# Attention and routed experts on one core: the row shifts are turned on VectorE in 32 by 32 blocks, and a few steps are given other places

## The chip, the cores and the metric

The kernel runs on one core of a Trainium2 chip. The metric is device microseconds of one launch, the median of the runs shown. The engines are called by the profile's names: PE is TensorE, DVE is VectorE, ACT is ScalarE, POOL is GpSimd and SP is SyncE, which here only issues transfers.

## The reference

One transformer layer over 4 batches of 1024 tokens, 128 wide. What matters here:

```python
x = x + layernorm(attention(layernorm(x)))   # 16 heads of 8; a relative position bias on the scores
x = x + layernorm(moe(layernorm(x)))         # 64 experts, 8 per token, picked from 4 of 8 groups; one shared expert

scores = einsum('bhqd,bhkd->bhqk', q, k) * scale
attn = softmax(scores + bias[q - k], axis=-1)
out = einsum('bhqk,bhkd->bhqd', attn, v)
```

The softmax needs the maximum of each row of scores. The routing ranks the tokens of each expert, keeps 128 per expert and adds their weighted outputs.

## The kernel before

**The stages.** `project_tokens` normalises and projects the tokens, `attend_and_route` does the attention and, chunk by chunk, the routing, `run_experts` and `finish` do the rest. The change lies in `attend_and_route` and the holder of its buffers, `Stacks`.

**Units, steps and slots.** The attention is cut into 32 units: batch, then half of the queries (512), then group of 4 heads (`unit_of`). A unit n has 32 steps j. In a step PE computes the transposed scores of 128 keys by 512 queries into one of the three banks `st_bank` (`scores_t`, L1646), and ACT takes their exponential into `probs` (L1550). After every fourth step PE multiplies a tile of four heads with the values into `pv_bank` (`times_values`, L1655, eight tiles of eight records per unit). Its last tile is done in the next unit's step 3; then ACT copies `pv_bank` to `unit_out` at step `J_UOUT` (L1485), and the next unit's first tile, at step 7, waits for that copy. Ahead of all this, in 16 slots per unit, PE computes the scores the other way round (`row_scores`, L307) and DVE reduces them to row maxima (`row_max`, L318 and L324). These slots run some 26 slots ahead, one in every second step, in two buffers `s_pair`; PE can't write a slot before DVE is through with the one two slots earlier.

**The shift.** The negated maximum of each row enters the scores as two more rows of the matrix product. POOL splits the 128 by 16 maxima in two bf16 parts (`split_shift`, L1300 and L1302, at its tile 3). At step `MTURN` PE turns the 128 by 32 tile with an identity (`turn_shift`, L1666), in a bank of the same ring of three; ACT copies it out (`shift_copy`, L1478); SP issues four transfers, each of which puts eight rows of 256 bytes into one row of the group's `q_stack` (`put_shift`, L858). The next unit's first `scores_t` waits for them on `shift_in`.

**The ring and the routing.** `st_bank` is handed out in an order written down by `ring_places`: steps, shifts and the PE jobs of routing. A chunk c of 512 tokens is done when its four units are; its routing is spread over the next four units by the table `EVEN` (for the last chunk but one by `TIGHT`), whose entries are (unit within the four, step or POOL tile). I call these four units u0 to u3. In u0 the sums of the softmax are inverted (DVE, step 14, L965), spread by eight SP transfers (L886), multiplied in by POOL (L1316) and projected by PE at step 28 (`project`, L1672). In u2 and u3 come the routing's DVE steps; in u3 PE ranks the tokens (`ranks`, L1698) after POOL's `choose` (L1382), ACT copies the ranks, POOL makes keys from them (`slots`), DVE takes the largest (`largest_keys`), and POOL scatters the rows to the table (L1411), one per tile, 31 tiles later. What is left of the scatters, and the last chunk's, follow after the units on POOL.

**SP's order in a unit**: the transfers that move `unit_out` (`move_out`), in u0 the eight that spread the reciprocals, then `put_shift` of the next unit, then in some units the load of the next batch's group (L245 and, last, L250), then clearing of tables.

Of the kernel before, what the change touches and what calls it, by code (L numbers as in the profile page):

```python
# [17 lines left out]
BF16 = mybir.dt.bfloat16  # L18
U32 = mybir.dt.uint32
ALU = mybir.AluOpType  # L20
# [3 lines left out]
P = 128  # L24
# [6 lines left out]
PER = CHUNK // P  # L31
EPS = 1e-5
SCALE = float(HD) ** -0.5
HG = 4
# [4 lines left out]
PART = P // HG  # L39
# [10 lines left out]
SHIFT_ROWS = 2  # L50
# [3 lines left out]
SIDES = 2  # L54
SIDE_HEADS = HG // SIDES
# [47 lines left out]
ALL_UNITS = B * UNITS  # L103
# [106 lines left out]
class Stacks:  # L210
# [3 lines left out]
    def __init__(self, ctx, nc):  # L214
        sb = lambda name, shape, dt=F32: ctx.enter_context(nc.sbuf_tensor(name, shape, dt))
        sem = lambda name: ctx.enter_context(nc.semaphore(name))
        self.q = [sb(f"q_stack{g}", [P, 2, HG, CHUNK], BF16) for g in range(GROUPS)]

        self.k_all = sb("k_stacks", [P, GROUPS, 2, HG, CHUNK], BF16)
        self.k = [self.k_all[:, g] for g in range(GROUPS)]  # L220
        self.probs = sb("probs", [P, P_SLOTS, CHUNK])
        self.values = sb("values", [P, GROUPS, TILES_T, HG * VW])
        self.loaded = [sem(f"loaded{g}") for g in range(GROUPS)]
        self.bias_rows_in = [sem(f"bias_rows_in{g}") for g in range(GROUPS)]
        self.ident16, self.no_rows = sb("ident16", [P, P], BF16), sb("no_rows", [P, P], BF16)
# [9 lines left out]
        self.no_rows_done, self.ident16_done = sem("no_rows_done"), sem("ident16_done")  # L235
# [92 lines left out]
def project_tokens(nc, x, ln_g, ln_b, w_qkv, b_qkv, w_rel_rows, q_table, k_table, ident_in, ident,  # L328
# [3 lines left out]
    with ExitStack() as ctx:  # L332
# [97 lines left out]
        def _(dve):  # L430
# [49 lines left out]
            V.tensor_copy(stacks.ident16[:], ident[:]).then_inc(stacks.ident16_done, 1)  # L480
# [173 lines left out]
J_UOUT, J_BO = 4, 10  # L654
# [7 lines left out]
    "ring": {"y": (0, 28), "xf": (2, 3), "logits": (2, 6), "ranks": (3, 14)},  # L662
# [4 lines left out]
    "sum": (3, 14), "quotient": (3, 16), "weights": (3, 18), "keys": ((3, 22), (3, 24)),  # L667
# [4 lines left out]
    "ring": {"y": (0, 28), "xf": (1, 28), "logits": (1, 31), "ranks": (3, 4)},  # L672
# [16 lines left out]
def MTURN(n):  # L689

    return 23 if n < 2 else 19
# [27 lines left out]
def ring_places():  # L719


    order = [("shift", 0)]
    for n in range(ALL_UNITS):
        for j in range(STEPS):
            order.append(("step", n * STEPS + j))
            if n < ALL_UNITS - 1 and j == MTURN(n):
                order.append(("shift", n + 1))
            if (n, j) == (BO_UNIT, J_BO):
                order.append(("bo", 0))
            if n >= GROUPS:  # L730
                order.extend((name, n // GROUPS - 1) for name, at in times_of(n)["ring"].items() if at == (n % GROUPS, j))
    order.append(("y", CHUNKS - 1))
    return {user: place for place, user in enumerate(order)}


def attend_and_route(nc, q_image, k_image, v_columns, bias_q_image, bias_k_image, consts, later, x_in, stacks, rows_of, w13, w2_t, table, results):
# [6 lines left out]
    with ExitStack() as ctx:  # L743
# [7 lines left out]
        ident, ident16, no_rows = consts["ident"], stacks.ident16, stacks.no_rows  # L751
# [3 lines left out]
        shift = sb("shift", [P, SHIFT_ROWS, HG * PER], BF16)  # L755
        shiftT = sb("shiftT", [SHIFT_ROWS * HG * PER, P], BF16)
# [54 lines left out]
        shift_done = sem("shift_done")  # L811
# [29 lines left out]
        def after(place_):  # L841
            return place_ + 1
# [9 lines left out]
        def put_shift(sp, n):  # L852
            _, half, g = unit_of(n)
            sp.wait_ge(bank_free, after(place["shift", n]))
            for side in range(SIDES):
                for p in range(SHIFT_ROWS):
                    r, first = SHIFT_AT[side] + p, (p * SIDES + side) * SIDE_HEADS * PER
                    sp.dma_start(q_stack[g][r:r + 1, half, SIDE_HEADS * side:SIDE_HEADS * (side + 1)].rearrange("o h i -> o (h i)"),  # L858
                                 shiftT[first:first + SIDE_HEADS * PER, :]).then_inc(shift_in, 16)

        PUT = 16 * SIDES * SHIFT_ROWS
# [4 lines left out]
        def _(sp):  # L866
# [23 lines left out]
            for n in range(ALL_UNITS):  # L890
# [6 lines left out]
                if n < ALL_UNITS - 1:  # L897
                    put_shift(sp, n + 1)
# [43 lines left out]
        def _(dve):  # L942
# [144 lines left out]

            for slot in range(SLOTS, FIRST_LEAD):
                row_max(dve, nc, stacks, slot, shift_done)
            for n in range(ALL_UNITS):  # L1090
                for j in range(0, STEPS, 2):
                    for slot in slots_at(n, j):
                        row_max(dve, nc, stacks, slot, shift_done)
                    if n < GROUPS:
                        continue
# [155 lines left out]
        def _(pool):  # L1251
# [43 lines left out]
            def split_shift(n):  # L1295
                pool.wait_ge(row_max_done, n + 1)

                if n >= 1:
                    pool.wait_ge(bank_ready, after(place["shift", n - 1]))
                G.tensor_copy(shift[:, 0, :], minus_max[:]).then_inc(shift_done, 1)  # L1300
                pool.wait_ge(shift_done, SHIFT_ROWS * n + 1)
                G.tensor_tensor(shift[:, 1, :], minus_max[:], shift[:, 0, :], ALU.subtract).then_inc(shift_done, 1)  # L1302
# [166 lines left out]
        def _(act):  # L1469
            A = nc.scalar  # L1470

            def shift_copy(n):
                at = place["shift", n]
                act.wait_ge(bank_ready, after(at))

                if n >= 1:
                    act.wait_ge(shift_in, n * PUT)
                A.copy(shiftT[:], st_bank[at % ST_BANKS][0:SHIFT_ROWS * HG * PER, 0:P]).then_inc(bank_free, 1)  # L1478

# [62 lines left out]
            shift_copy(0)  # L1542
            for n in range(ALL_UNITS):
                for j in range(STEPS):
# [8 lines left out]
                    if n < ALL_UNITS - 1 and j == MTURN(n):  # L1553
                        shift_copy(n + 1)
# [70 lines left out]
        def _(pe):  # L1625
            M = nc.tensor.matmul
            pe.wait_ge(stacks.ident16_done, 1)
# [91 lines left out]
            turn_shift(0)  # L1719
# [4 lines left out]
            for n in range(ALL_UNITS):  # L1724
# [3 lines left out]
                for j in range(STEPS):  # L1728
# [3 lines left out]
                    if n < ALL_UNITS - 1 and j == MTURN(n):  # L1732
                        turn_shift(n + 1)
# [483 lines left out]
```

## Time and profile before

| | before |
|---|---|
| median of 3 runs | 1079.69 us (1079.29 to 1082.32) |
| profiled execution, own time | 1079.77 us |
| its span, first to last instruction | 1077.6 us |
| the 32 units | 91.5 us to about 840 us |
| PE busy, share of the span | 881.5 us (82%) |
| DVE busy | 814.2 us (76%) |
| ACT busy | 687.1 us (64%) |
| POOL busy | 559.9 us (52%) |

The own time is 2.2 us above the span, and 0.1 us above the median of the runs. Matmuls are pipelined, so their durations overlap: the distance from one to the next tells more than the length of one. An idle time in brackets is put down to what ended last before the instruction began.

### The profile page before, as it was taken

How to read it: one execution, taken by the hardware profiler on the slowest of the kernel's cores; microseconds unless marked ns; L12 is line 12 of the kernel's file. 1: busy time of each engine (PE TensorE's matmuls, PEld its weight loads, DVE VectorE, ACT ScalarE, POOL GpSimd, SP SyncE). 2: the span in 40 equal slices, each digit the busy share in tenths (PEclk: the TensorE clock that was granted, in tenths of full speed). 3: DMA queues.
4: the chain of work that ended last, by engine and by line, in shares of the span. 5: the costliest groups of instructions: out<-in, count | busy, mean ns of one | idle time of the engine just before them, and what ended most of it. 6: DMA issues, size and time to landing. Idle time of an engine off the chain costs nothing. (4 is left out here: it accounts for less than half of the span.)

```text
span 1077.6 us, 16455 instructions
## 1 busy us (share of the span) xinstructions
PE 881.5 (82%) x5114; PEld 280.8 (26%) x5190; DVE 814.2 (76%) x1335; ACT 687.1 (64%) x1416; POOL 559.9 (52%) x730
## 2 busy tenths in 40 slices
PE   6647899999999999999999999999997553376375
PEld 3311222222222222222222222222221232264132
DVE  5797888889988988999898899899882262143057
ACT  5714777787788778778877877877787321163013
POOL 6780120023454745555474555646458777277735
PEclk9866999999999999999999999999999876586589
DMA  4894333011233231123322212100024000440197
GB/s 132 262 257 91 85 90 94 14 40 40 68 87 136 96 96 44 42 50 95 110 83 93 44 40 50 41 6 5 16 84 161 16 2 4 135 120 24 45 402 274
DMA packets 110717, 96.35 MB, mean 89 GB/s; under 512 B 51486, under 2 KB 86592, under 8 KB 109222
## 3 DMA queue, kind: packets, MB, share of 16 engines
q1 hardware_dynamic: 93382, 88.12, 27.2%
q0 software_dynamic: 14336, 4.25, 1.8%
q10 hardware_dynamic: 2912, 2.93, 1.3%
q8 instruction: 41, 0.67, 0.3%
q14 instruction: 46, 0.38, 0.1%
HBM read 49.36 MB, written 65.24 MB: 106 GB/s over the span
## 5 line engine op out<-in xcount | busy, mean ns | idle before, releaser
L318 DVE TENSOR_REDUCE half_max<-s_pair 128x2 f32<-128x1024 f32 x512 | 605.9, 1215 | 69.3 <-PE s_pair L307 65.5
L1550 ACT ACTIVATE probs<-st_bank 128x512 f32<-128x512 f32 x1024 | 541.8, 603 | 157.5 <-PE st_bank L1646 155.5
L1411 POOL DMA_INDIRECT table<-rows,keys_i x256 | 256.4, 1002 | 137.9 <-issue 67.6
L1646 PE MATMUL st_bank<-q_stack,k_stacks 98*128 98x512 bf16 (+1 forms) x948 | 297.9, 387 | 13.6 <-ACT probs L1550 10.1
L1655 PE MATMUL pv_bank<-probs,values 128*9 128x512 f32 x2048 | 268.9, 595 | 8.2 <-ACT unit_out L1485 4.2
L307 PE MATMUL s_pair<-k_stacks,q_stack 64*128 64x512 bf16 x1024 | 202.9, 396 | 22.4 <-DVE half_max L318 17.2
L307 PEld LDWEIGHTS s_pair<-k_stacks,q_stack 64*128 64x128 bf16 x1024 | 49.1, 93 | 340.8 <-DVE half_max L318 179.6
L1646 PEld LDWEIGHTS st_bank<-q_stack,k_stacks 98*128 98x128 bf16 (+1 forms) x1024 | 76.8, 97 | 161.1 <-issue 80.5
L1864 POOL DMA_INDIRECT results<-out,ids x64 | 62.4, 975 | 37.0 <-ACT out L1926 21.7
L1300 POOL CAST shift<-minus_max 128x16 bf16<-128x16 f32 x32 | 6.5, 203 | 106.2 <-DVE minus_max L324 106.2
L1881 DVE SCALAR_TENSOR_TENSOR behind<-probs,const_behind 128x256 f32<-128x256 f32 (+15 forms) x16 | 4.8, 299 | 65.3 <-PEq L743 30.2
L2113 ACT ACTIVATE const_xfT<-const_xfT,lessE,rstdE 128x128 f32<-128x128 f32 x32 | 13.4, 483 | 58.2 <-POOL lessE L2106 58.2
L1655 PEld LDWEIGHTS pv_bank<-probs,values 128*9 128x9 f32 x2048 | 31.9, 88 | 62.4 <-issue 53.2
L1951 PE MATMUL s_pair<-const_ident,probs 128*128 128x128 f32 x64 | 14.0, 357 | 28.9 <-PEq L743 28.9
L1926 ACT ACTIVATE out<-psY,w_cur 128x128 f32<-128x128 f32 x64 | 18.3, 368 | 23.6 <-PE psY L1973 23.3
L1911 ACT COPY xeT<-s_pair 128x512 f32<-128x512 f32 x16 | 9.4, 587 | 35.4 <-PE s_pair L1951 35.4
L1973 PE MATMUL psY<-k_stacks,h 64*128 64x128 f32 x128 | 15.0, 368 | 18.7 <-DVE h L1899 18.7
L2068 DVE TENSOR_TENSOR probs<-probs 128x1024 f32<-128x1024 f32 (+1 forms) x5 | 5.0, 997 | 33.0 <-PEq L1803 33.0
L1349 POOL TENSOR_SCALAR scores<-scores 128x256 f32<-128x256 f32 x7 | 6.1, 866 | 33.1 <-ACT scores L1521 33.1
L1478 ACT CAST shiftT<-st_bank 32x128 bf16<-32x128 f32 x32 | 7.9, 246 | 24.0 <-PE st_bank L1666 24.0
L1316 POOL TENSOR_TENSOR att<-sums_t,recip_t 128x512 f32<-128x512 f32 x7 | 8.9, 1272 | 26.2 <-DMA recip_t<-packed 26.2
L1991 PE MATMUL psY<-const_shared,const_ident 128*128 128x512 f32 x8 | 6.1, 910 | 18.3 <-DMA results<-out,ids 18.3
(271 smaller groups left out, 895.6 us busy)
## 6 DMA issues: line engine op xcount, KB each, us to landing
results<-zeros SPq DMA_DIRECT2D x8, 2048.0 KB, 7.4
table<-blank SPq DMA_DIRECT2D x8, 772.0 KB, 6.0
probs<-table SPq DMA_DIRECT2D x16, 386.0 KB, 3.4
q_stack<-q_image SPq DMA_DIRECT2D x96, 64.0 KB, 2.6
k_stacks<-k_image SPq DMA_DIRECT2D x96, 64.0 KB, 2.8
k_image<-k_piece SPq DMA_DIRECT2D x16, 256.0 KB, 3.2
table<-rows,keys_i POOLq DMA_INDIRECT x256
k_stacks<-results SPq DMA_DIRECT2D x2, 2048.0 KB, 17.2
```

Of the source, the lines that this page charges most:

```text
L307: mm = nc.tensor.matmul(stacks.s_pair[slot % S_SLOTS][:, side * CHUNK:(side + 1) * CHUNK], stacks.q[g][own, half, head, tile * P:(tile + 1 ...
L318: nc.vector.tensor_reduce(halves[:, h:HG:SIDE_HEADS, tile, half], stacks.s_pair[slot % S_SLOTS][:].rearrange("p (s k) -> p s k", s=SIDES), ...
L1411: pool.indirect_dma_start(out=table, out_offset=bass.IndirectOffsetOnAxis(ap=keys_i[c % 2][:, pick:pick + 1], axis=0), in_=rows[c % 2][:, ...
L1550: A.activation(probs[:, s % P_SLOTS, :], st_bank[at % ST_BANKS][:], ACT.Exp).then_inc(bank_free, 1)
L1646: M(bank(at)[:], k_stack[g][own, tile // PER, h, tile % PER * P:(tile % PER + 1) * P], q_stack[g][own, half, h, :], start=True, stop=True) ...
L1655: mm = M(pv_bank[PART * h:PART * h + VW, :], values[:, n % GROUPS, tile, VW * h:VW * (h + 1)], probs[:, (s + h) % P_SLOTS, :], start=(tile ...
L1864: pool.indirect_dma_start(out=results, out_offset=bass.IndirectOffsetOnAxis(ap=ids[a][:, q:q + 1], axis=0), in_=out[a][:, q, :], in_offset ...
L1911: A.copy(xeT[r % 2][:], psX[r % 2]).then_inc(xeT_ready, 1)
L1926: A.activation(out[r % OUT_DEEP][:, q, :], psY[r % 2][q % 2][:, q // 2 * P:(q // 2 + 1) * P], ACT.Copy, scale=w_cur[r % OUT_DEEP][:, q:q + ...
L1951: mm = nc.tensor.transpose(psX[a][:, q * P:(q + 1) * P], xe[r % DEEP][:, q, 0:DIM], ident[:])
L1973: mm = M(psY[a][q % 2][:, m * P:(m + 1) * P], h[a][half:half + F, m * P:(m + 1) * P], down_w[r][half:half + F, m * DIM:(m + 1) * DIM], sta ...
L2113: ins = nc.scalar.activation(whole[:, t, :], whole[:, t, :], ACT.Identity, scale=rstd[:, t:t + 1], bias=less[:, t:t + 1])
```

## The change

The shift is laid out as sides, heads and tiles, then parts, so that DVE's transpose of blocks of 32 by 32 leaves each block of 32 tokens in a quarter of the partitions. PE's turn, its bank in the ring and ACT's copy go away, and with them the bf16 identity. DVE turns the tile once per unit, right behind the row maximum of step 18 (24 in units 0 and 1), when POOL's split has been done. The turned tile then goes to `q_stack` in eight transfers (side by quarter) of 16 runs of 64 bytes in place of four of eight runs of 256 bytes. SP issues all eight, but for the shifts of units 1 and 2, where ACT issues side 1's four at steps 26 to 29 of units 0 and 1. Beside that, `J_UOUT` goes from step 4 to 3, the ranks from step 14 to 17 of u3 (`TIGHT`: 4 to 8), the keys from 22 and 24 to 24 and 26, and in the tail DVE makes a pair's slots before the shared expert's products instead of after them.

```diff
-J_UOUT, J_BO = 4, 10
+J_UOUT, J_BO = 3, 10
 EVEN = {
-    "ring": {"y": (0, 28), "xf": (2, 3), "logits": (2, 6), "ranks": (3, 14)},
+    "ring": {"y": (0, 28), "xf": (2, 3), "logits": (2, 6), "ranks": (3, 17)},
...
-    "sum": (3, 14), "quotient": (3, 16), "weights": (3, 18), "keys": ((3, 22), (3, 24)),
+    "sum": (3, 14), "quotient": (3, 16), "weights": (3, 18), "keys": ((3, 24), (3, 26)),
 TIGHT = {
-    "ring": {"y": (0, 28), "xf": (1, 28), "logits": (1, 31), "ranks": (3, 4)},
+    "ring": {"y": (0, 28), "xf": (1, 28), "logits": (1, 31), "ranks": (3, 8)},
-def MTURN(n):
-    return 23 if n < 2 else 19
+def TURN(n):
+    return 24 if n < 2 else 18
 def ring_places():
-    order = [("shift", 0)]
+    order = []
...
-            if n < ALL_UNITS - 1 and j == MTURN(n):
-                order.append(("shift", n + 1))
-        shift = sb("shift", [P, SHIFT_ROWS, HG * PER], BF16)
-        shiftT = sb("shiftT", [SHIFT_ROWS * HG * PER, P], BF16)
+        shift = sb("shift", [P, SIDES, SHIFT_ROWS, SIDE_HEADS * PER], BF16)
+        shiftT = sb("shiftT", [P, PART], BF16)
+        def put_shift(engine, n, sides=range(SIDES), quarters=range(HG)):
+            engine.wait_ge(shift_turned, n + 1)
+            for side in sides:
+                for b in quarters:
+                    r, first = SHIFT_AT[side], PART * b + side * SHIFT_ROWS * SIDE_HEADS * PER
+                    rows = q_stack[g][r:r + SHIFT_ROWS, half, SIDE_HEADS * side:SIDE_HEADS * (side + 1)].rearrange("p h (t i) -> p (h t) i", t=PER)
+                    engine.dma_start(rows[:, :, PART * b:PART * (b + 1)],
+                                 shiftT[first:first + SHIFT_ROWS * SIDE_HEADS * PER, :]).then_inc(shift_in, 16)
...
-                    put_shift(sp, n + 1)
+                    put_shift(sp, n + 1, range(1) if n < 2 else range(SIDES))
+            def turn_shift(n):
+                dve.wait_ge(shift_done, SHIFT_ROWS * (n + 1))
+                if n >= 1:
+                    dve.wait_ge(shift_in, n * PUT)
+                V.transpose(shiftT[:], shift[:].rearrange("p s c r -> p (s c r)")).then_inc(shift_turned, 1)
...
                     for slot in slots_at(n, j):
                         row_max(dve, nc, stacks, slot, shift_done)
+                    if n < ALL_UNITS - 1 and j == TURN(n):
+                        turn_shift(n + 1)
...
                 choose_pair(v)
+                pair_slots(v)
                 shared_h(2 + 2 * v)
                 shared_h(3 + 2 * v)
-                pair_slots(v)
...
-                    if n < ALL_UNITS - 1 and j == MTURN(n):
-                        shift_copy(n + 1)
+                    if n < 2 and TURN(n) + 2 <= j < TURN(n) + 2 + HG:
+                        quarter = j - TURN(n) - 2
+                        put_shift(act, n + 1, range(1, SIDES), range(quarter, quarter + 1))
...
-            def turn_shift(n):
-                pe.wait_ge(shift_done, SHIFT_ROWS * (n + 1))
-                M(bank(place["shift", n])[0:SHIFT_ROWS * HG * PER, 0:P], shift[:].rearrange("p c r -> p (c r)"), ident16[:],
-                  start=True, stop=True).then_inc(bank_ready, 1)
```

## Rows read from the trace of the kernel before

**Rows 1.** Busy time by unit, units 23 (u3) to 26 (u2); columns named in its head.

```profile
core 0: us, PE busy (x) PEld busy (x) DVE busy (x) ACT busy (x) POOL busy (x), PEclk, DMA share, GB/s
631.29:655.47 24.18, 22.10 (x141) 5.33 (x143) 23.61 (x43) 17.70 (x35) 16.99 (x24) 1.00 0.21 46
655.47:678.71 23.24, 22.57 (x137) 6.12 (x138) 19.55 (x19) 17.72 (x36) 10.79 (x13) 1.00 0.22 45
678.71:700.86 22.15, 21.47 (x128) 5.00 (x129) 20.92 (x34) 19.52 (x42) 13.22 (x19) 1.00 0.15 30
700.86:724.72 23.86, 22.88 (x139) 6.13 (x141) 21.48 (x28) 18.61 (x39) 11.32 (x15) 1.00 0.04 7
```

**Rows 2.** PE in order of time, unit 24: start us, us, instruction, [idle before].

```profile
656.45 1.04 PE L1655 MATMUL pv_bank<-probs,values 128*9 128x512 f32 x8
...
659.39 1.05 PE L1655 MATMUL pv_bank<-probs,values 128*9 128x512 f32 x8 [0.17 <-ACT unit_out L1485]
...
664.79 1.04 PE L1655 MATMUL pv_bank<-probs,values 128*9 128x512 f32 x8
...
667.75 0.22 PE L1666 MATMUL st_bank<-ident,shift 128*32 128x128 bf16 x1 [0.19 <-ACT probs L1550]
667.76 1.06 PE L1655 MATMUL pv_bank<-probs,values 128*9 128x512 f32 x8
...
674.70 0.38 PE L1672 MATMUL st_bank<-bo_rows,ones 128*128 128x512 bf16 x1
...
678.28 0.60 PE L1646 MATMUL st_bank<-q_stack,k_stacks 98*128 98x512 bf16 x2
```

**Rows 3.** Who waited for ACT's copy of `unit_out` (L1485): us in total, times.

```profile
  PE pv_bank L1655: 4.2, 24
```

**Rows 4.** PE in order of time, three stretches: its waits for POOL.

```profile
109.19 0.23 PE L1666 MATMUL st_bank<-ident,shift 128*32 128x128 bf16 x1 [0.70 <-POOL shift L1302]
...
641.91 0.20 PE L1698 MATMUL st_bank<-chosen,before 128*128 128x64 bf16 x1 [0.83 <-POOL chosen L1382]
...
822.32 0.20 PE L1698 MATMUL st_bank<-chosen,before 128*128 128x64 bf16 x1 [2.14 <-POOL chosen L1382]
```

**Rows 5.** DVE in order of time, units 23 and 24.

```profile
644.05 1.23 DVE L318 TENSOR_REDUCE half_max<-s_pair 128x2 f32<-128x1024 f32 x1 [0.20 <-PE s_pair L307]
...
663.19 0.19 DVE L324 TENSOR_REDUCE minus_max<-half_max 128x16 f32<-128x32 f32 x1
...
666.23 0.55 DVE L965 RECIPROCAL packed<-packed 128x64 f32<-128x64 f32 x1 [0.37 <-DMA sums_t<-unit_out]
```

**Rows 6.** SP's issues in order of time, unit 24.

```profile
666.81 5.09 SPq L886 DMA_DIRECT2D recip_t<-packed  x8
671.95 2.75 SPq L858 DMA_DIRECT2D q_stack<-shiftT  x4
...
680.35 1.48 SPq L250 DMA_DIRECT2D values<-v_columns  x1
```

**Rows 7.** POOL in order of time, unit 24.

```profile
673.32 1.27 POOL L1316 TENSOR_TENSOR att<-sums_t,recip_t 128x512 f32<-128x512 f32 x1 [2.69 <-DMA recip_t<-packed]
```

**Rows 8.** The page's transfers by line: KB each, median us from issue to landing.

```profile
values<-v_columns SPq DMA_DIRECT2D x16, 144.0 KB, 2.7
```

**Rows 9.** PE in order of time, unit 25: first slot of the newly loaded group.

```profile
686.30 0.39 PE L307 MATMUL s_pair<-k_stacks,q_stack 64*128 64x512 bf16 x2
```

**Rows 10.** SP's issues of the shift, all units: ns min/median/max, first and last start.

```profile
L858 SPq DMA_DIRECT2D q_stack<-shiftT x128: 623/632/840, 83.5 to 811.8; - x128
```

**Rows 11.** All engines in order of time at the start of unit 0.

```profile
83.51 2.89 SPq L858 DMA_DIRECT2D q_stack<-shiftT  x4
...
90.83 1.04 PE L1646 MATMUL st_bank<-q_stack,k_stacks 98*128 98x512 bf16 x2 [2.81 <-DMA q_stack<-shiftT]
```

**Rows 12.** ACT in order of time, projection stage: a copy and issues of transfers.

```profile
59.14 0.36 ACTq L270 DMA_DIRECT2D q_stack<-bias_q_image  x1
59.18 0.59 ACT L581 COPY vst<-psV 128x512 f32<-128x512 f32 x1
```

**Rows 13.** POOL by line, 811 to 925 us: count | busy us, mean ns | idle before.

```profile
L1411 POOL DMA_INDIRECT table<-rows,keys_i x76 | 75.3, 990 | 26.2 <-issue 24.2 <-ACT rows L1507 0.9 <-POOL rows L1458 0.8
```

More of the change, by code:

```diff
@@ L224, in __init__ @@
         self.bias_rows_in = [sem(f"bias_rows_in{g}") for g in range(GROUPS)]
-        self.ident16, self.no_rows = sb("ident16", [P, P], BF16), sb("no_rows", [P, P], BF16)
+        self.no_rows = sb("no_rows", [P, P], BF16)
         self.q_stored, self.k_stored, self.v_stored = ([sem(f"{t}_stored{a}") for a in range(2)] for t in "qkv")
@@ L234, in __init__ @@
         self.gaps_done, self.ones_done = sem("gaps_done"), sem("ones_done")
-        self.no_rows_done, self.ident16_done = sem("no_rows_done"), sem("ident16_done")
+        self.no_rows_done = sem("no_rows_done")
 def load_side(engine, stacks, q_image, k_image, b, g, side):
@@ L479, in _ @@
             V.memset(stacks.no_rows[:], 0.0).then_inc(stacks.no_rows_done, 1)
-            V.tensor_copy(stacks.ident16[:], ident[:]).then_inc(stacks.ident16_done, 1)
             for slot in range(SLOTS):
@@ L750, in attend_and_route @@
         loaded, bias_rows_in = stacks.loaded, stacks.bias_rows_in
-        ident, ident16, no_rows = consts["ident"], stacks.ident16, stacks.no_rows
+        ident, no_rows = consts["ident"], stacks.no_rows
         probs = stacks.probs
@@ L810, in attend_and_route @@
         zeros_done, cleared, blanked = sem("zeros_done"), sem("cleared"), sem("blanked")
-        shift_done = sem("shift_done")
+        shift_done, shift_turned = sem("shift_done"), sem("shift_turned")
         shift_in = sem("shift_in")
@@ L850, in attend_and_route @@
         SCATTERED = 16 * PER * TOPK
-        def put_shift(sp, n):
+        def put_shift(engine, n, sides=range(SIDES), quarters=range(HG)):
             _, half, g = unit_of(n)
[L854 to L861, printed above, removed]
+            engine.wait_ge(shift_turned, n + 1)
[5 more added lines that the diff above has]
+                                 shiftT[first:first + SHIFT_ROWS * SIDE_HEADS * PER, :]).then_inc(shift_in, 16)
+        PUT = 16 * SIDES * HG
         CLEAR_AT = [n for n in range(CHUNKS, ALL_UNITS) if n % UNITS in (1, 2, 3, 4)][:CHUNKS]
@@ L1086, in shared_h @@
                 V.tensor_tensor(s_h[c % 2], s_pair[c % 2][:, CHUNK:2 * CHUNK], s_h[c % 2], ALU.mult).then_inc(s_h_done, 1)
+            def turn_shift(n):
[3 more added lines that the diff above has]
+                V.transpose(shiftT[:], shift[:].rearrange("p s c r -> p (s c r)")).then_inc(shift_turned, 1)
+            turn_shift(0)
             for slot in range(SLOTS, FIRST_LEAD):
@@ L1298, in split_shift @@
                 if n >= 1:
-                    pool.wait_ge(bank_ready, after(place["shift", n - 1]))
-                G.tensor_copy(shift[:, 0, :], minus_max[:]).then_inc(shift_done, 1)
+                    pool.wait_ge(shift_turned, n)
+                by_side = minus_max[:].rearrange("p (s r) -> p s r", s=SIDES)
+                G.tensor_copy(shift[:, :, 0, :], by_side).then_inc(shift_done, 1)
                 pool.wait_ge(shift_done, SHIFT_ROWS * n + 1)
-                G.tensor_tensor(shift[:, 1, :], minus_max[:], shift[:, 0, :], ALU.subtract).then_inc(shift_done, 1)
+                G.tensor_tensor(shift[:, :, 1, :], by_side, shift[:, :, 0, :], ALU.subtract).then_inc(shift_done, 1)
             def then(ins):
@@ L1470, in _ @@
             A = nc.scalar
[L1472 to L1478, printed above, removed]
             def out_copy(n):
@@ L1540, in shared_keep @@
                 A.copy(k["shared"][:, c * PER:(c + 1) * PER, :].rearrange("p t d -> p (t d)"), s_pair[c % 2][:, 0:CHUNK]).then_inc(s_kept, 1)
-            shift_copy(0)
             for n in range(ALL_UNITS):
@@ L1626, in _ @@
             M = nc.tensor.matmul
-            pe.wait_ge(stacks.ident16_done, 1)
             pe.wait_ge(stacks.no_rows_done, 1)
@@ L1717, in shared_down @@
                 mm.then_inc(s_down, 1)
-            turn_shift(0)
             for slot in range(SLOTS, FIRST_LEAD):
@@ L1731, in _ @@
                     scores_t(n * STEPS + j)
-                    if n < ALL_UNITS - 1 and j == MTURN(n):
-                        turn_shift(n + 1)
                     if (n, j) == (BO_UNIT, J_BO):
```

## The prediction, made before the run

> **What bounds the kernel now.** I read the windows of four units first, because the change touches each of them in another way [rows 1]. The reader is to see that TensorE is at its full clock (1.00, the 2.4 GHz level) in all four, and that the unit before a routing is through, u3, is another case than the rest: DVE is busy for 23.61 of 24.18 us there, in the others PE is nearer to full.
>
> Then PE's own order in one unit [rows 2]. From 659.39 to 664.79 lie two groups of four steps: 5.40, so 2.70 us each. That is PE's pace. Two groups are longer: 656.45 to 659.39 takes 2.94, since the first values tile waits for ACT's copy of `unit_out`, and 664.79 to 667.76 takes 2.97, since the turn stands in it and waits in turn for a bank of the ring. So two items that the change removes are worth 0.24 and 0.27 us each time that PE sets the pace.
>
> Where DVE sets it they are worth nothing. In u3 PE's ranks wait 0.83 for POOL [rows 4], yet DVE waits for PE only 0.20 after it [rows 5]: of the 0.83 all but 0.20 was slack. I count DVE as the pace of u3 and of the second half of u2, where the gate's steps begin.
>
> Last, the tail. From 811 to 925 us POOL scatters 76 times, 0.99 us each and 0.30 apart, nearly without a hole [rows 13]. So time won late in the units (the 2.14 in front of the last but one ranks [rows 4], the moved keys, the earlier pair's slots) is not won at the end. What counts is how much earlier POOL's chain starts, that is what has been gathered by about unit 29.
>
> The sum is made against the profiled execution, 1079.77 us (span 1077.6 and 2.2 around it), 0.1 above the median of the runs. About 0.3%, 3.2 us, can be told from no change.
>
> **The turn leaves PE.** 0.27 per turn where PE sets the pace. Unit 0: 0.8, since the turn waited 0.70 for POOL there [rows 4], with about 0.1 for its own issue. Units 1 and 3: 0.27 each, 0.54. The seven u1: 1.9. The seven u0: between 0 and 0.27, as PE's projection at step 28 waits for something else in them: it starts at 674.70 [rows 2], 0.11 after POOL's multiplication ends (673.32 + 1.27 = 674.59), and that waited 2.69 for the spread reciprocals [rows 7], issued from 666.81 [rows 6] right behind DVE's reciprocal (666.23 + 0.55), which waited 0.37 for the sums [rows 5]. With `unit_out` copied a step earlier this 0.37 can shrink. I take 0.15, seven times 1.05. u2 and u3: nothing. Sum +4.3.
>
> **`unit_out` is copied a step earlier.** PE waited for that copy 24 times [rows 3], 0.17 in the row of unit 24 and 0.24 with the hop around it [rows 2]. I leave out six of them, from u2 to u3, where DVE sets the pace, and the one of unit 31, too late to count: 17 times 0.24 = +4.1. ACT has the time, it is busy 17.7 of 23.2 in u0.
>
> **DVE turns the tile.** No transpose is in the trace. The nearest row by shape is DVE's small reduction on the same 128 partitions, 0.19 [rows 5]; the next instruction begins some 0.08 before it is done, so 0.11 net. Below this lies 0, above it a copy of 128 by 64 at the 0.55 of the reciprocal [rows 5], 0.47 net. I take 0.11, because 32 columns in bf16 are nearest to the reduction. It counts twice per chunk (turns in u2 and u3), for six chunks: −1.3 (0 to −5.6). Against it, six times the 0.20 that DVE waited for PE in u3, as the ranks come later: +1.2. Net −0.1. In u0 and u1 DVE is idle for 1.2 to 3.7 us a unit [rows 1], which covers it. The turn's wait adds nothing: POOL's split ended ahead of PE's step 23 even in unit 0 (109.19 [rows 4]), and DVE turns behind a slot that PE writes later, at step 24. If it did wait, the row maxima behind it would be late, and PE with its two buffers one slot after them.
>
> Here the Trainium skill can be set beside the row: "VectorE: DVE Perf Modes", section "The three transpose paths", gives 311 ns for a 128 by 128 bf16 tile in 32 by 32 blocks, for a tile four times as wide as this one. By 0.31 this part would be an estimated −2.8 in place of −1.3, and the whole 1076.4.
>
> **Eight transfers in place of four, on SP.** SP issues the shift's four in 2.75, 0.69 each [rows 6]; the issue alone is 0.62 to 0.84 [rows 10]. Eight take 2.75 longer. In u1, u2 and u3 the shift has time: from step 18 to the unit's end are 14 steps of 0.675, 9.4, and eight issues with 1.42 for the landing (below) are 6.9. In u0 it stands behind the eight spreads (5.09 [rows 6]). Its last issue ended at 671.95 + 2.75 = 674.70 and would end at 677.45; PE needs it at 678.28 [rows 2]. That leaves 0.83 for the landing. From the end of the last spread (666.81 + 5.09 = 671.90) to POOL's start (673.32) are 1.42 [rows 6, 7], landing and wake together, an upper bound. So the stall at the start of u1 is between 0 and 0.6; I take 0.3, seven times: −2.1.
>
> Behind the shift on SP stands, in three of these units, the load of the next group's values, issued at 680.35 [rows 6]. At 683.1 it lands 2.7 later [rows 8], 685.8, or, if the landing counts from the end of its long issue of 1.48, at 687.3. The first slot of the new group is at 686.30 [rows 9]. Between 0 and 1.0 each; I take −0.7 for the three. The clearing of tables behind it has nobody waiting soon.
>
> **Units 0 and 1, and the start.** ACT issues four transfers in each of two units. An issue on ACT took 0.36 and ran beside a copy of 0.59 [rows 12]; at that it is free. At SP's 0.63 [rows 10] it outlasts such a copy, pushes the next exponential and with it perhaps a bank of the ring. With all of it on the path 8 × 0.63 = 5.0 is the other end; I take 0.08 each, a little over the 0.04 by which 0.63 outlasts 0.59: −0.6. The last of these issues comes at step 29, three steps ahead of its reader; it is the tightest of all landings. At the start PE waited until 90.83 for the first shift, whose last issue ended at 86.40 [rows 11]: 4.4, of which only some 1.4 can be this landing. Four more issues (2.75) without PE's and ACT's hop (some 0.35: the matmul 0.2 [rows 2] and a copy) come to 0 to −2.4. I take 0, since what is in front of them in the queues set the time, not the issue.
>
> **At nothing.** The ranks, keys and pair's slots: DVE sets the pace of u3, and POOL's scatters hide the rest [rows 13]; without that cover the keys would cost two slots, some 2.5 us a chunk. The dropped identity lies ahead of the units, where one copy is hidden.
>
> Sum: 4.3 + 4.1 − 0.1 − 2.1 − 0.7 − 0.6 = 4.9, so 1079.8 − 4.9 = **1074.9**.
>
> **Rivals.** *DVE doesn't bind u2 and u3 as I read it*, PE's stalls there count too: six ranks at 0.83, twelve turns at 0.27 and six copies at 0.24 are 9.7 more, 1065. For it speaks that DVE's share in u2 is only 21.48 of 23.86 [rows 1]; against it that DVE waited 0.20 where PE waited 0.83.
>
> *The gains are given back*, no change: stalls at u1 of 0.6 (4.2 in seven), the start 2.4, ACT 2, beside the gains as counted: 8.3 − 4.2 − 2.4 − 2.0 = −0.3, about 1080, with somewhat less of each 1077 to 1082. All of it is inside the bounds above; against it speaks that three of them must come together.
>
> *The issue sets the time.* If an issue from sixteen short runs costs the longest 0.84 [rows 10] and its gap, 0.90 apart, the eight of u0 end 1.7 later than counted, and all of it is stall at u1: seven times 1.7 is 12, so 1087; the three loads move with their readers. From about 0.78 apart it eats the gain. Against it: the runs of eight issues show 0.64 apart (5.09 / 8) [rows 6], and the median issue is hardly above the least [rows 10].
>
> *The landing is slower.* Each transfer moves 16 runs of 64 bytes in place of eight of 256, 128 runs per unit in place of 32. Were the landing twice the 1.42, the stall in u0 is 2.0 in place of 0.3: seven times 1.7 is 12 more, some 1087; from 0.7 more it eats the gain. No row bears on such short runs. The Trainium skill, "DMA: Bandwidth & Descriptors", section "Specifications", says that below 512 bytes a transfer does a read-modify-write; the runs of 256 were below that already, so by it this rival gets no more than its small chance.
>
> **How the numbers follow.** The forecast (1072 to 1077.5) 0.52; DVE doesn't bind (1062 to 1070) 0.10; given back (1077 to 1082) 0.23; the issue 0.08; the landing 0.07. The range 1065 to 1082 leaves out the two slower ones and the far half of the first, 0.2. Faster by over 0.3% (below 1076.5): 0.9 of 0.52 and 0.10, 0.57. Within: the rest of it and nearly all given back, 0.27. Slower (above 1082.9): 0.16.
>
> **What the changed profile would show.** PE's two long groups, 2.94 and 2.97, at 2.70 in u1; nobody waiting for the copy of `unit_out`. u3 still about 24 us with DVE nearly full, and a transpose near 0.19 in it; if u3 falls by 0.8 and more, DVE did not bind. SP's eight issues of the shift in some 5.5, and at the start of u1 a wait of PE for the shift of about 0.3; 1.5 or more there proves a slower rival, and the issue's length says which. In units 1 and 2 a wait of PE for the shift would be ACT's late issues. POOL's chain of scatters starting earlier by about as much as the end: if it starts earlier and the end doesn't follow, the tail took it.

## The result and the profile after

The changed kernel takes 1066.78 us (median of 4 runs, 1064.63 to 1067.26), the kernel before 1079.49 (median of 4): a ratio of 0.9878, interval 0.9861 to 0.9896, 13 us or 1.2% faster. The forecast was 4.9 us. The time lies in the stated range, near its lower end, but the gain is more than twice the forecast one.

The windows of the same four units of the changed kernel (busy time by engine, granted clock, DMA share), to be set beside [rows 1]:

```profile
core 0: us, PE busy (x) PEld busy (x) DVE busy (x) ACT busy (x) POOL busy (x), PEclk, DMA share, GB/s
619.94:643.25 23.31, 22.00 (x141) 5.16 (x142) 23.00 (x44) 17.81 (x34) 16.27 (x24) 1.00 0.19 43
643.25:666.06 22.81, 22.30 (x135) 5.99 (x137) 19.90 (x20) 17.71 (x35) 11.58 (x14) 1.00 0.27 53
666.06:687.68 21.62, 21.30 (x127) 4.92 (x128) 20.73 (x35) 19.52 (x41) 13.23 (x19) 1.00 0.21 47
687.68:711.65 23.97, 23.07 (x139) 6.00 (x140) 21.58 (x29) 18.45 (x38) 11.33 (x15) 1.00 0.04 6
```

The clock is the same. u3 fell from 24.18 to 23.31, u0 from 23.24 to 22.81, u1 from 22.15 to 21.62, u2 didn't fall. u3, which the forecast had held to be DVE's, gave most, and DVE is still busy for nearly all of it.

PE in order of time, unit 24 of the changed kernel, beside [rows 2]:

```profile
644.23 1.05 PE L1657 MATMUL pv_bank<-probs,values 128*9 128x512 f32 x8
...
646.93 1.05 PE L1657 MATMUL pv_bank<-probs,values 128*9 128x512 f32 x8
...
652.33 1.04 PE L1657 MATMUL pv_bank<-probs,values 128*9 128x512 f32 x8
...
655.02 1.04 PE L1657 MATMUL pv_bank<-probs,values 128*9 128x512 f32 x8
...
661.95 0.38 PE L1669 MATMUL st_bank<-bo_rows,ones 128*128 128x512 bf16 x1
...
665.63 0.60 PE L1648 MATMUL st_bank<-q_stack,k_stacks 98*128 98x512 bf16 x2
```

The two long groups are at PE's pace: 644.23 to 646.93 is 2.70 where 2.94 stood, 652.33 to 655.02 is 2.69 where 2.97 stood. At 665.63, the start of u1, PE's weight load (PEld) still waits for the eight transfers, but hardly longer than its usual gap, as in the second line:

```profile
665.63 0.11 PEld L1648 LDWEIGHTS st_bank<-q_stack,k_stacks 98*128 98x128 bf16 x2 [0.33 <-DMA q_stack<-shiftT]
...
668.33 0.11 PEld L1648 LDWEIGHTS st_bank<-q_stack,k_stacks 98*128 98x128 bf16 x2 [0.23 <-ACT probs L1552]
```

That is 0.10 lost. In the u1 of the last five chunks (units 13, 17, 21, 25 and 29) the wait is 0.23, 0.23, 0.23, 0.33 and 0.31: the landing comes between just in time and 0.10 late, where the forecast had 0.3 late each time.

What PE waited for between 170 and 770 us, us in total, times and longest (the largest rows), first in the kernel before, then in the changed one:

```profile
PE st_bank L1698 <- POOL chosen L1382: 6.0, 6, 1.2
PE st_bank L1646 <- ACT probs L1550: 5.2, 33, 0.2
PE st_bank L1666 <- ACT probs L1550: 3.7, 20, 0.2
PE s_pair L307 <- DVE half_max L318: 3.5, 15, 0.3
PE pv_bank L1655 <- ACT unit_out L1485: 3.3, 19, 0.2
```

```profile
PE s_pair L307 <- DVE half_max L318: 8.1, 36, 0.3
PE st_bank L1648 <- ACT probs L1552: 6.2, 38, 0.2
```

The waits of the ranks, the turn and the copy, 13.0 together, are gone; the wait for DVE grew by 4.6. So by these brackets about a third of them was given back to DVE.

To take the change apart, I use one measure in every profile: the distance from the first values tile of a unit to that of the next, here of units 12 to 15 (u0 to u3 of one chunk), worked out from PE's rows. Last column: the time as a ratio to that of the kernel before, run beside it, with its interval.

| kernel | u0 | u1 | u2 | u3 | sum | ratio |
|---|---|---|---|---|---|---|
| before | 23.23 | 23.49 | 22.87 | 23.83 | 93.42 | 1 |
| changed | 22.71 | 23.22 | 22.71 | 22.97 | 91.61 | 0.9878 (0.9861 to 0.9896) |
| copy alone | 22.99 | 23.51 | 22.62 | 23.82 | 92.94 | 0.9943 (0.9921 to 0.9964) |
| ranks and keys alone | 23.24 | 23.49 | 22.87 | 22.96 | 92.56 | 0.9952 (0.9931 to 0.9974) |
| turn alone | 23.10 | 23.20 | 22.97 | 23.90 | 93.17 | 1.0002 (0.9987 to 1.0016) |
| all but the turn | 22.99 | 23.49 | 22.62 | 22.95 | 92.05 | 0.9919 (0.9892 to 0.9945) |
| changed, copy back | 23.10 | 23.19 | 22.96 | 22.95 | 92.20 | 0.9935 (0.9909 to 0.9961) |
| changed, ranks and keys back | 22.70 | 23.21 | 22.71 | 23.91 | 92.53 | 0.9947 (0.9926 to 0.9969) |
| changed, keys back | 22.70 | 23.21 | 22.71 | 23.88 | 92.50 | 0.9910 (0.9892 to 0.9928) |
| keys alone | 23.23 | 23.49 | 22.87 | 23.80 | 93.39 | 1.0006 (0.9990 to 1.0023) |
| changed, transpose four times | 22.71 | 23.21 | 22.99 | 23.17 | 92.08 | 0.9928 (0.9905 to 0.9952) |

Runs of one kernel spread by several us (the changed one 1060.87 to 1068.43 in another set), so the unit lengths, which but for single units agree to 0.02 from chunk to chunk, tell more than the medians.

### The profile page after: what moved, and what is told of

Read it like the earlier page. It is cut to its first block and busy times, and to the rows that moved or that the text cites. A ratio compares the mean times of both kernels' runs of the same rounds, so it can differ in the third digit from the quotient of the medians.

```text
span 1065.0 us, 16492 instructions
## 1 busy us (share of the span) xinstructions
PE 879.2 (83%) x5088; PEld 277.3 (26%) x5158; DVE 811.9 (76%) x1366; ACT 686.8 (64%) x1384; POOL 560.0 (53%) x730
## 3 DMA queue, kind: packets, MB, share of 16 engines
q10 hardware_dynamic: 3056, 2.94, 1.2%
## 5 line engine op out<-in xcount | busy, mean ns | idle before, releaser
L1488 ACT COPY unit_out<-pv_bank 128x512 f32<-128x512 f32 x32 | 18.9, 591 | 2.7 <-PE pv_bank L1657 1.2
```

The lines of the kernel that those rows point to most:

```text
L1488: A.copy(unit_out[:], pv_bank[:]).then_inc(unit_out_done, 1)
```

## The experiments

**Parts alone.** Two theories stood against each other: that DVE sets the pace of u3, so that PE's stall there was slack but for 0.20 us (the recorded step), and that the stall was on the path.

```diff
-J_UOUT, J_BO = 4, 10
+J_UOUT, J_BO = 3, 10
```

> Only J_UOUT goes from step 4 to step 3. The recorded step: 17 boundaries at 0.24 us, 4.1 us off, about 1075.4. The rival, that the boundary from u2 to u3 counts as well (DVE does not bind there) and that the reciprocals' chain in u0, which starts with this copy, comes earlier, so that the longer projections of units 4, 8 and 20 (0.13, 0.40 and 0.67 us over the others' interval of 3.81) go to 3.81 too: 24 times 0.24 and 1.2, about 7 us off, 1072.5. The recorded step leaves the boundary from u2 to u3 at 2.94 or lets DVE take it back elsewhere in u3.

Measured: 1071.9 against 1078.34, 6.1 us by the ratio (3.9 to 8.5), between the two expectations. By the units: u0 is 0.24 shorter and u2 0.25, u1 and u3 are as they were. The boundary from u2 to u3 does count, and the one from u3 to u0 does not: the reverse of what was assumed, with the same sum of 0.48 a chunk. The long projections of units 8 and 20 did not settle the point: they come and go between profiles of one kernel (unit 8 took 22.71 in one profile of the changed kernel and 24.16 in the next).

```diff
-... "ranks": (3, 14)},  ...  "keys": ((3, 22), (3, 24)),
+... "ranks": (3, 17)},  ...  "keys": ((3, 24), (3, 26)),
```

In `TIGHT` the ranks go from 4 to 8.

> Only the ranks (step 14 to 17, in the last chunk but one 4 to 8) and the keys (22, 24 to 24, 26) move. The recorded step: DVE sets the pace of u3, so only the 0.20 us that DVE waited for PE come back, six times, 1.2 us, about 1078.3. The rival, that PE's stall of 0.83 was on the path of u3: 0.5 to 0.8 a chunk, 3 to 5 us off, about 1075.5, with u3 at some 23.1 to 23.3 between its values tiles in place of 23.83.

Measured: 0.9952, 5.2 us, and u3 from 23.83 to 22.96, as much as in the whole change. The recorded 1.2 us is outside the interval (2.8 to 7.4).

The third takes the kernel after and undoes copy, ranks, keys and pair's slots, so that the turn's edits stand alone.

> Only the turn goes to DVE with its eight transfers; copy, ranks, keys and pair's slots stay. The recorded terms: 4.3 for PE's turn less 1.3 for DVE, 2.1 and 0.7 for SP's queue and 0.6 for ACT, 0.4 worse or better than nothing, about 1079 to 1080. The rival, that the start is 1.4 us earlier, that u3 and u2 gain the 0.27 of the turn less the transpose's 0.11 and that SP's queue costs little: 5 to 6 us off, about 1074. Both expect, since the reciprocals' chain keeps its old place, a wait of PE for the shift at the start of u1; by the landing of 1.02 us that the changed kernel shows it should be about 0.2 to 0.4.

Measured: 1.0002 (0.9987 to 1.0016), no change, as the recorded terms had it, though 1.5 us either way would not have shown. By the units, u1 is 0.29 shorter and u0 0.13, u2 and u3 are 0.10 and 0.07 longer, and units 1 to 3 are 0.6 shorter together.

The fourth leaves the turn on PE and makes the other edits.

> The change without the turn: copy, ranks, keys and pair's slots moved, PE's turn, ACT's copy and SP's four transfers as before. The recorded terms: 4.1 and 1.2, about 5.3 us off, 1074.3. The rival (u3's stalls on the path, the reciprocals earlier): 7 and 3 to 5, 10 to 12 us off, 1068 to 1070.

Measured: 1068.6, by the ratio 8.7 us (5.9 to 11.6), with the median at the rival's figure and the recorded 5.3 outside the interval. It is the sum of copy and ranks by the units: 93.42 − 0.48 − 0.86 = 92.08, measured 92.05. With the turn the chunk is at 91.61, 0.44 less, while the turn alone took 0.25 off: most of the difference is u0, where the turn gives 0.28 beside the copy and 0.13 without it.

**Parts taken back.** First the changed kernel itself.

> The changed kernel itself, for a ratio and a second profile beside the other runs. By the first measurement 0.988 (1065 to 1067 against some 1078). In the second profile the units keep their lengths (u0 22.71, u1 23.22, u2 22.71, u3 22.96); the first values tile, at 94.9 before and 93.2 to 96.3 in other kernels in which nothing at the start was changed, and the last reads of the results may differ by 1 to 3 us: if they do, what the start and the end gave in the first profile is scatter of an execution and no gain of the change.

Measured: 1066.05, 0.9862 (0.9823 to 0.9901), units as expected; the first values tile at 95.49 in place of 94.91.

```diff
-J_UOUT, J_BO = 3, 10
+J_UOUT, J_BO = 4, 10
```

> The changed kernel with J_UOUT at 4 again. If the eight issues on SP are paid for by the earlier copy (the reciprocals' chain starts with it), this loses more than the 0.24 of a boundary in u0: the projection waits (units 8 and 20 by 0.4 to 2) and the shift of u1 is 0.1 to 0.4 late, so u0 goes from 22.71 to 23.1 and more, in all 6 to 7 us over the changed kernel, about 1073 against 1078 of before. If SP's queue has its own time, only the boundaries come back: 17 to 20 times 0.24, 4 to 5 us.

Measured: 1071.85, 5.8 over the changed kernel. u0 goes to 23.10, 0.39 more, and u2 to 22.96, 0.25 more. Of the 0.39 some 0.24 is the boundary, so about 0.15 is paid in u0 for the reciprocals' chain that starts later. Most of it can be seen: PE's weight load at the start of u1 waits 0.31 to 0.33 for the transfers in all five of units 13 to 29, so 0.1 is lost each time. The copy does shelter the eight transfers, by a smaller amount than 0.4.

> The changed kernel with the ranks at step 14 (4) and the keys at 22 and 24 again. By the theory that PE's stall of 0.83 is nearly all on the path: u3 back from 22.96 to about 23.9 (23.92 in the kernel with the turn alone), six times 0.9, 5 to 5.5 us over the changed kernel, ratio 0.9925 to 0.9935. By the recorded step: 1.2 us over it.

Measured: 1074.04, 0.9947, 8.0 over the changed kernel in the same set, where 5 to 5.5 was expected; u3 at 23.91, 0.94 more than in the changed kernel. In unit 30, with the old place of `TIGHT`, it takes 24.06 where the changed kernel takes 19.54. Its profile is 6.1 us behind the first one of the changed kernel at the start of unit 30, 10.6 at that of unit 31, and 6.9 at POOL's last scatter: most of the late 4.5 is absorbed, as forecast. What the median lost beyond that is not explained.

```diff
-put_shift(sp, n + 1, range(1) if n < 2 else range(SIDES))
+put_shift(sp, n + 1, range(SIDES))
```

> The changed kernel with all eight transfers on SP in units 0 and 1 too, none on ACT. SP's issues end 4 times 0.66, 2.6 us, later than its four do, the landing of the shifts of units 1 and 2 is then 1 to 2.6 us late (in the changed kernel PE takes them within 0.04 us of the last landing), so 2 to 4 us in two units, less the 0.6 that unit 0 lost in its second half, where ACT issued. If ACT's issues cost as much as SP's queue, no difference.

ACT's issues are taken out as well. Measured: 1070.87, 4.8 over the changed kernel. PE in this kernel (start of units 1 and 2), and SP's issues ahead of the second:

```profile
114.45 0.61 PE L1648 MATMUL st_bank<-q_stack,k_stacks 98*128 98x512 bf16 x2 [2.04 <-DMA q_stack<-shiftT]
...
140.17 0.60 PE L1648 MATMUL st_bank<-q_stack,k_stacks 98*128 98x512 bf16 x2 [2.89 <-DMA q_stack<-shiftT]
```

```profile
133.91 5.20 SPq L858 DMA_DIRECT2D q_stack<-shiftT  x8
```

The eight issues end at 139.11 and PE starts at 140.17: 1.06 for the landing of the short runs. Handing side 1 to ACT in these two units is worth some 4 us (the first values tile of unit 4 comes 97.4 us behind that of unit 0, in the changed kernel 92.7 to 93.3).

**Does DVE set the pace?** Three further transposes into a spare tile in each u2 and u3.

> The changed kernel with DVE's transpose made four times instead of once (three of them into a spare tile) in the units u2 and u3 of a chunk, so 3 times 0.12, about 0.37 us of DVE's time more in each. If DVE sets the pace there, u2 goes from 22.71 to about 23.1 and u3 from 22.96 to about 23.3, 13 units by 0.37, 4.8 us over the changed kernel. If PE sets it there, nothing, or less than 0.1 a unit.

Measured: 0.9928, u2 +0.28 and u3 +0.20. DVE in unit 23 of this kernel, and of the changed one:

```profile
638.41 0.39 DVE L1094 STREAM_TRANSPOSE spareT<-shift 128x32 bf16<-128x32 bf16 x3
638.72 0.17 DVE L1095 STREAM_TRANSPOSE shiftT<-shift 128x32 bf16<-128x32 bf16 x1
638.81 0.38 DVE L1066 SCALAR_TENSOR_TENSOR rows<-chosen,rows 128x256 f32<-128x256 bf16 x1
```

```profile
635.08 0.20 DVE L1093 STREAM_TRANSPOSE shiftT<-shift 128x32 bf16<-128x32 bf16 x1
635.20 0.44 DVE L1066 SCALAR_TENSOR_TENSOR rows<-chosen,rows 128x256 f32<-128x256 bf16 x1
```

One transpose takes 0.12 from its start to the next instruction's, four take 0.40: they overlap, so the three cost 0.28 and not the 0.37 of the expectation. u2 pays all of the 0.28, u3 0.20 of it. DVE does set the pace there, in u3 for the larger part. The rival in the prediction that reached 1065 by denying this has the time and two of its three terms: the stall of the ranks and the copy from u2 to u3 did count. Its twelve turns gave nothing (u2 0.09 longer with the turn, u3 0.02), and its reason does not hold. (Its 9.7 also counts the ranks at 0.83 on top of the 0.20 that the sum had; with 0.63 it is 8.5.)

**What the ranks and keys did then.** The keys alone were put back, with the ranks at 17:

> The changed kernel with the ranks where it has them (17) and the keys back at steps 22 and 24. POOL ends the keys' last operation some 2 us before DVE takes the first of them at step 24, so a slot earlier by 1.35 should still do or just miss by up to 0.7 us a chunk, and the gain in u3 is then the ranks' alone: u3 22.96 to 23.3. By the rival that the keys' place carries part of the gain: DVE stalls at step 22 by 1.2 or more and u3 goes to 23.8 and over.

Measured: u3 at 23.88, all of the gain gone. DVE in unit 23 of this kernel:

```profile
642.80 1.21 DVE L318 TENSOR_REDUCE half_max<-s_pair 128x2 f32<-128x1024 f32 x1
644.55 0.35 DVE L1073 MAX8 keys<-key 128x8 f32<-128x64 f32 x2 [0.54 <-POOL key L1406]
```

And the keys alone moved, in the kernel before:

> The kernel before with the keys alone moved (22, 24 to 24, 26), the ranks at step 14 as before. If the 0.9 us of u3 needs both moves, because a wait of PE for POOL at 14 and one of DVE for POOL at 22 stand behind each other for the same time: nothing, u3 at 23.8, ratio 0.998 to 1.002. If the keys' place alone carries it: u3 at about 23.0, 4.8 us off, ratio 0.9955.

Measured: 1.0006, u3 23.80: nothing. So neither move is worth anything alone. With the ranks at 14 PE stalls for POOL; with the ranks at 17 and the keys at 22, DVE stalls for POOL instead, and u3 is as long. The rows hold 0.6 of that second stall (1.75 from start to start, where the instruction behind a row maximum follows after 1.14); the other 0.3 is not accounted for. Both moves are needed. The kernels with ranks and keys back and with the keys alone back have the same units, yet 0.9947 and 0.9910: in unit 30 the second keeps the changed place of `TIGHT`, of which little is left at the last scatter, so part of that distance stays unexplained.

Where DVE lost the time in the kernel before is to be seen in its order around the stall, unit 23 (the row of 644.05 in [rows 5] stands between the second and the third line here), and in POOL's, whose scatter runs beside the last:

```profile
643.10 0.41 DVE L1048 TENSOR_REDUCE wsum<-picked 128x4 f32<-128x256 f32 x1
643.54 0.31 DVE L1050 TENSOR_SCALAR wsum<-wsum 128x4 f32<-128x4 f32 x1
...
645.20 0.17 DVE L1056 RECIPROCAL wrec<-wsum 128x4 f32<-128x4 f32 x1
645.40 0.71 DVE L1059 SCALAR_TENSOR_TENSOR rows<-picked,wrec 128x256 f32<-128x256 f32 x1
```

```profile
645.07 1.00 POOL L1411 DMA_INDIRECT table<-rows,keys_i  x1 [0.66 <-issue]
```

The same in the changed kernel:

```profile
632.19 0.31 DVE L1050 TENSOR_SCALAR wsum<-wsum 128x4 f32<-128x4 f32 x1
632.26 1.22 DVE L318 TENSOR_REDUCE half_max<-s_pair 128x2 f32<-128x1024 f32 x1
633.40 0.17 DVE L1056 RECIPROCAL wrec<-wsum 128x4 f32<-128x4 f32 x1
633.60 0.42 DVE L1059 SCALAR_TENSOR_TENSOR rows<-picked,wrec 128x256 f32<-128x256 f32 x1
```

```profile
633.72 1.19 POOL L1422 DMA_INDIRECT table<-rows,keys_i  x1 [0.66 <-issue]
```

Without the stall the row maximum follows L1050's start by 0.07 (632.19 to 632.26), with it by 0.51 (643.54 to 644.05): 0.44 lost, though the idle time in brackets is 0.20, as the bracket counts only from the end of an instruction that would have been overlapped. Then L1059 takes 0.71 in place of 0.42, since DVE comes to it while a scatter of POOL runs: 0.29 more. 0.44 and 0.29 are 0.73, and u3 gained 0.86 in the run with the ranks and keys alone; 0.13 stays open. The 0.29 recurs: in five u3 (units 11 to 27) L1059 takes 0.70 to 0.72 in every kernel in which it begins 0.33 behind a scatter (before, copy alone, turn alone, keys alone, ranks and keys back), and 0.42 or 0.43 in every one in which it begins 0.12 ahead of it (changed, ranks and keys alone, keys back, copy back, all but the turn). In unit 31 it begins 0.69 behind a scatter of 1.05 and takes 0.42 or 0.43 in both groups. No run was made to force the overlap; the first one under "A better version?" met another instruction of POOL.

**The tail.** The pair's slots behind the products again:

> The changed kernel with the pair's slots behind the shared expert's products again, in the tail. The recorded step: nothing, since POOL's scatters (0.99 and 0.30 apart) fill the tail; the scatters from 811 us on and the span keep their distance. The rival: POOL waits for the first keys of the last chunk, and the last scatter comes later by the two products, about 1 to 2.5 us.

Measured: 1065.37, 0.9885 (0.9852 to 0.9917), beside the changed kernel in the same set:

> The changed kernel once more, beside the three above, for their ratios: 1065 to 1067.

1066.57, 0.9877 (0.9861 to 0.9894). No difference; the last scatters of the two profiles lie within 1 us of each other. The end scatters by itself. PE near the end in the first profile of the changed kernel, and in the second:

```profile
1035.36 3.70 PE L2053 MATMUL psY<-k_stacks,const_ident 128*128 128x512 f32 x8 [1.19 <-DMA k_stacks<-results]
1041.47 5.40 PE L2053 MATMUL psY<-k_stacks,const_ident 128*128 128x512 f32 x8 [2.41 <-DMA k_stacks<-results]
```

```profile
1043.08 3.70 PE L2053 MATMUL psY<-k_stacks,const_ident 128*128 128x512 f32 x8 [2.17 <-DMA k_stacks<-results]
```

In the first, after 2.41 us without work, the granted clock of that group was 0.67 (1.2 GHz in a part of it, 2.4 in the rest) and it took 5.40; in the second, after 2.17, 1.00 and 3.70.

The kernel before again:

> The kernel before once more, for a second profile of it. Ratio 1.00. The units u0 to u3 keep their lengths but for the projections of single units (8 and 20), and the first values tile lies between 93 and 97: what differs between the two profiles of the same kernel at the start, in these units and after 1010 us, is scatter of an execution.

1.0007 (0.9994 to 1.0021). The first values tile: 96.32 and 96.68 in the two profiles of before, 93.2 to 96.4 in all others, 93.36 in the one with the keys alone, which changes nothing at the start. The 1.4 us by which the changed kernel's units began earlier can't be put down to the change.

**A better version?** DVE's work moved out of the first half of u3:

```diff
-"sum": (3, 14), "quotient": (3, 16), "weights": (3, 18),
+"sum": (3, 14), "quotient": (3, 18), "weights": (3, 20),
```

> The changed kernel with the quotient two steps (16 to 18) and the weights two steps (18 to 20) later in u3, so that some 0.5 us of DVE's work leaves the first half of u3, where PE waits for it, for the second, where the values tiles are at 2.70. If DVE binds only in the first half: up to 0.5 a chunk off, u3 22.96 to 22.5, 3 us. If DVE is full to the unit's end (idle 0.3 of 22.5 us): nothing.

Measured: 1065.24, 0.9877 (0.9855 to 0.9900); u3 23.13, 0.17 longer than in the changed kernel. The moved L1059 now began under another instruction of POOL, and took 0.63 in place of 0.42:

```profile
635.80 0.63 DVE L1059 SCALAR_TENSOR_TENSOR rows<-picked,wrec 128x256 f32<-128x256 f32 x1
```

```profile
635.72 1.12 POOL L1403 TENSOR_SCALAR key<-ranks_sb 128x256 f32<-128x256 f32 x1
```

So this run does not say whether DVE is full to the unit's end.

> As the one before, with the weights at step 22 and the turn of u3 at step 20 in place of 18. The turn's 0.12 leaves the first half as well: 0.1 a chunk more, or nothing where DVE is full; but the landing of the shift, 1.25 us ahead of its reader, comes 1.35 later, so PE waits some 0.1 for it at the start of u0: together within 0.3 us a chunk of the changed kernel, either way.

Measured: 1068.42, 0.9917 (0.9894 to 0.9939); u3 22.91, 0.05 less, with L1059 back at 0.43 and L1066 at 0.56 in place of 0.44. Of the half us moved hardly anything came back, which fits a DVE that is full to the unit's end but does not show it cleanly. And three of the u0 (units 8, 16 and 24) took 1.2 to 3 us longer in its profile. In unit 24 a group of 4.71 stands ahead of the projection, and DVE waits there for the sums:

```profile
659.26 0.55 DVE L965 RECIPROCAL packed<-packed 128x64 f32<-128x64 f32 x1 [2.67 <-DMA sums_t<-unit_out]
```

Units 8, 16 and 24 are those in which SP issues the eight transfers of the shift, then the load of a group, and only then moves the sums; the eight begin at 639.61 here and at 635.31 in the changed kernel, with unit 24's first values tile at 647.33 and 646.93. So the later turn came back through SP's queue. Neither beats the changed kernel.

## Why the prediction was wrong

**The pace.** PE at 2.70 a group, and DVE in the later part of u2 and in u3: right, by the transposes added there. Wrong at the boundary from u2 to u3, where the copy's stall did count.

**The ranks and keys: the step that failed.** "DVE waits for PE only 0.20 after it [rows 5]: of the 0.83 all but 0.20 was slack", six times 0.20, 1.2 us. The mechanism, DVE as the pace, was right; the price of the stall to DVE was read wrong. It was 0.73, in two pieces that the bracket doesn't hold: an overlap that was lost (0.44 from start to start in place of 0.20 from end to start) and an instruction that met POOL's scatter (0.29). u3 gained 0.86 and the part alone 5.2 us. That the keys' move was needed for it was not in the prediction at all: it stood "at nothing". The sign set down, that a fall of u3 by 0.8 and more would mean that DVE did not bind, misled for the same reason: u3 fell by 0.87, DVE did bind, and had been held up itself.

The Trainium skill, "GPSIMD Engine Reference", section "1. Specifications", says that GpSimd's interfaces to SBUF are shared with VectorE, with contention where a VectorE instruction has two SBUF inputs. L1059 has two; the trace agrees: it took 0.71 where it came second, 0.33 behind the scatter's start, and ended 0.04 after the scatter, and 0.42 where it came first, the scatter then taking 1.19 in place of 1.00.

**What it adds up to.** Per chunk the recorded terms give 0.58: copy 0.48, ranks 0.20, turn −0.10 (0.27 in u1, 0.15 − 0.30 in u0, twice −0.11). The units gave 1.81: copy 0.48, ranks and keys 0.86, turn beside the copy 0.44. So the ranks are 0.66 short and the turn 0.54, by an estimate over six and seven chunks some 4 us each: the 8 us by which the forecast fell short. That the time still lies in the range comes from the rival that the range was drawn wide for, not from the sum.

**The copy.** 4.1 forecast, 6.1 measured with 4.1 inside the interval; by the units 0.48 a chunk, as forecast, but with the boundary from u2 to u3 in place of the one from u3 to u0: the size came out by luck.

**The turn: the other step that failed, by its size.** Alone it is worth nothing that the times show, and the recorded terms (4.3 − 1.3 − 2.1 − 0.7 − 0.6) said −0.4. Beside the copy it takes 0.44 off a chunk: the terms for SP's queue, −2.1, and the loads behind it, −0.7, were mis-sized. The stall at the start of u1 was 0.10 at most, not 0.3; and of the three loads one was waited for, in unit 17, for 0.34 (0.66 in the second profile):

```profile
490.11 0.39 PE L307 MATMUL s_pair<-k_stacks,q_stack 64*128 64x512 bf16 x2 [0.34 <-DMA values<-v_columns]
```

SP, DVE and POOL in unit 24 of the changed kernel:

```profile
654.09 5.11 SPq L886 DMA_DIRECT2D recip_t<-packed  x8
659.24 5.31 SPq L858 DMA_DIRECT2D q_stack<-shiftT  x8
```

```profile
653.51 0.55 DVE L965 RECIPROCAL packed<-packed 128x64 f32<-128x64 f32 x1
```

```profile
660.61 1.27 POOL L1327 TENSOR_TENSOR att<-sums_t,recip_t 128x512 f32<-128x512 f32 x1 [2.75 <-DMA recip_t<-packed]
```

DVE's reciprocal no longer waits for the sums (0.37 in [rows 5]); the eight issues take 5.31, not 5.50, and end at 664.55, and PE starts at 665.63, 1.08 later, where the bound taken from [rows 6, 7] was 1.42. So it misses by the 0.10 above. The u0 share of PE's turn, taken at 0.15, was the whole 0.28 in unit 12.

**ACT's issues.** −0.6 forecast; in unit 0 the group that holds them took 3.33 in place of 2.70 (0.63), in unit 1 nothing was lost there. PE's weight load at the starts of units 1 and 2 waited 0.54 and 0.44 for the transfers, where 0.29 is usual behind two slots: 0.4 more, the late issues that the prediction named as a sign. An issue took 0.62 to 0.67 on ACT (but for the first, put at 1.44 in unit 0), and the next exponential began behind it.

**The transpose.** 0.20, net 0.12, against 0.11 taken, as the row of the reduction had it.

**The start.** Taken at 0; whether the change gave something is lost in the scatter of 93.2 to 96.7.

**The tail.** The moved pair's slots: nothing, right. Time won in unit 30 was for the most part absorbed, right.

**The slower rivals.** Issues of the shift from short runs took 0.611 (median of 248), less than the 0.632 of the longer ones [rows 10], and PE began 1.06 to 1.08 behind the last issue where it waited for SP's: neither happened. The sentence of the Trainium skill on transfers below 512 bytes ("DMA: Bandwidth & Descriptors", section "Specifications") bears on both sizes alike. The landing of the 64-byte runs, 1.06 to 1.08, lies under the bound of 1.42 that [rows 6, 7] gave for another transfer, so no price of the shorter runs is to be seen here.

## What to carry to other kernels

An engine that is busy 98% of a stage can still lose time to a stall elsewhere: read the wait from start to start against the same pair without the stall, not from the end of the instruction before, and look whether an instruction behind the stall has become longer. Two steps that both wait for the same third engine hide each other: moving one shows nothing, so move them together before giving either up. A transfer that just fits beside another edit has hardly a price there, and a larger one without it: price edits on one chain together.

## What the runs showed of the hardware

A DVE instruction with two SBUF inputs (L1059) that began 0.33 behind the start of a scatter of POOL ended with it, 0.71 in place of 0.42; begun 0.12 ahead of it, it made the scatter longer (1.19 in place of 1.00). Eight transfers of sixteen runs of 64 bytes were issued 0.65 to 0.71 apart, and PE, waiting for them, began 1.06 to 1.08 after the last issue. Four transposes of 128 by 32 in a row took 0.40 from the first start to the next instruction's, one 0.12.
